# A two-layer block on one core: the first layer's feed-forward run batch by batch among the attention batches

**Profile.** The page is one execution under the profiler, slowest core; times in us unless marked ns, Lnnn a source line. Parts: engine busy times, 40 slices in busy tenths (PEclk is TensorE's granted clock), DMA queues, the critical chain, the costliest instruction groups (busy, mean ns, idle before and its releaser), DMA issues. The chain is left out here.

```text
span 887.7 us, 17573 instructions
## 1 busy us (share of the span) xinstructions
PE 531.0 (60%) x7316; PEld 409.8 (46%) x7316; DVE 570.7 (64%) x1036; ACT 279.6 (31%) x682; POOL 230.8 (26%) x322
## 2 busy tenths in 40 slices
PE   0343752445646499633655745765988672599981
PEld 0232532334434144432544434544665451599981
DVE  6679589659795958577671776256565238378743
ACT  3330242123144344005344052242412232245520
POOL 2000000000000000030582880860681007123444
PEclk9765875775665599865658757776868855699985
DMA  8442050041000100075005004120000052646314
GB/s 317 137 93 51 1 107 0 2 85 23 1 0 13 37 1 0 16 147 126 4 27 120 7 7 98 20 44 7 9 8 11 9 236 71 251 158 220 119 53 126
DMA packets 52064, 61.27 MB, mean 69 GB/s; under 512 B 25408, under 2 KB 45392, under 8 KB 47504
## 3 DMA queue, kind: packets, MB, share of 16 engines
q1 hardware_dynamic: 50176, 55.15, 23.0%
q0 software_dynamic: 1808, 4.99, 1.9%
HBM read 45.24 MB, written 13.63 MB: 66 GB/s over the span
## 5 line engine op out<-in xcount | busy, mean ns | idle before, releaser
L778 PE MATMUL psum<-arena 32*32 32x16 f32 (+20 forms) x5480 | 368.6, 280 | 251.1 <-DVE arena L1417 67.8
L778 PEld LDWEIGHTS psum<-arena 98*32 98x32 bf16 (+7 forms) x5480 | 265.4, 128 | 354.1 <-issue 104.2
L1851 POOL TENSOR_TENSOR arena<-arena 128x31 f32<-128x31 f32 (+15 forms) x124 | 67.5, 544 | 9.7
L1849 POOL TENSOR_TENSOR arena<-arena 128x31 f32<-128x31 f32 (+15 forms) x124 | 64.2, 518 | 9.7
L1206 ACT ACTIVATE arena<-psum 128x512 f32<-128x512 f32 (+1 forms) x48 | 35.4, 737 | 62.8 <-PE psum L778 62.5
L1402 DVE RECIPROCAL arena<-arena 128x512 f32<-128x512 f32 x16 | 53.6, 3353 | 0.5
L1237 ACT ACTIVATE psum<-psum,arena 128x256 f32<-128x256 f32 (+7 forms) x128 | 45.7, 371 | 26.2 <-DVE arena L1478 26.2
L1488 DVE TENSOR_REDUCE arena<-psum 128x2 f32<-128x512 f32 (+1 forms) x48 | 41.4, 862 | 18.6 <-PE psum L778 18.3
L1149 ACT ACTIVATE arena<-arena 128x255 f32<-128x255 f32 x64 | 27.1, 495 | 72.7 <-DVE arena L1380 72.7
L1394 DVE TENSOR_TENSOR_SCAN arena<-arena 128x255 f32<-128x255 f32 x64 | 42.6, 728 | 3.6 <-ACT arena L1149 3.4
L1862 POOL TENSOR_TENSOR fc_second_parts<-arena,fc_first_parts 128x2048 fp32r<-128x2048 f32 x6 | 27.9, 4651 | 64.1 <-ACT fc_first_parts L1305 64.1
(11 more groups left out here) (176 smaller groups left out, 917.9 us busy)
## 6 DMA issues: line engine op xcount, KB each, us to landing
arena<-fc SPq DMA_DIRECT2D x16, 1024.0 KB, 5.7
arena<-parts SPq DMA_DIRECT2D x40, 256.0 KB, 4.5
parts<-arena SPq DMA_DIRECT2D x16, 384.0 KB, 3.2
arena<-parts SPq DMA_DIRECT2D x40, 128.0 KB, 5.4
dispatched<-arena SPq DMA_DIRECT2D x1, 2048.0 KB, 18.4
arena<-arena SPq DMA_DIRECT2D x128, 8.0 KB, 1.8
arena<-dispatched SPq DMA_DIRECT2D x8, 256.0 KB, 3.2
expert_rows<-arena SPq DMA_DIRECT2D x8, 256.0 KB, 2.2
```

Source lines behind the costliest of these rows:

```text
L778: return nc.tensor.matmul(out, lhsT, rhs, start=start, stop=stop)
L1849: link(G_.tensor_tensor(tmp, A3[:, k + 1:BLK, k:k + 1].to_broadcast([P, rows, w]), X3[:, k:k + 1, 0:w].to_broadcast([P, rows, w]), ALU.mult))
L1851: ins = G_.tensor_tensor(X3[:, k + 1:BLK, 0:w], X3[:, k + 1:BLK, 0:w], tmp, ALU.add)
```

**Starting point.**

| | kernel before |
|---|---|
| time, median of 3 | 886.89 us |
| profiled execution: its time / its span | 889.51 us / 887.7 us |
| VectorE (DVE) busy | 570.7 us, 64% |
| TensorE (PE) busy | 531.0 us, 60% |
| ScalarE (ACT) busy | 279.6 us, 31% |
| GpSimd (POOL) busy | 230.8 us, 26% |
| mean granted TensorE clock | 0.731 |

**Computes.**

```python
def _bi_wkv(r, k, v, w, u, time_emb):          # k = v = f
    ek = exp(minimum(k, 30)); ekv = ek * v
    # a = a * decay + ekv_t, b = b * decay + ek_t, forward (nf, df) and backward (nb, db)
    euk = exp(minimum(u + k, 30))
    num = nf + nb - ekv + euk * v
    den = df + db - ek + euk
    return sigmoid(r) * (num / maximum(den, 1e-8)) * (0.8 + 0.2 * tf)

def ternarize(W):                              # W1 1024 x 256, W2 256 x 1024
    delta = 0.05 * max(abs(W)); mask = abs(W) > delta
    return sum(abs(W) * mask) / max(sum(mask), 1) * sign(W) * mask

def ffn0(x):
    h = gelu(x @ ternarize(W1).T + b1)
    y = h @ ternarize(W2).T + b2
    scale = max(abs(y)) / 7 + 1e-8             # over all four batches
    return clip(round(y / scale), -7, 7) * scale

x = x + attention0(wkv(x, f, f, w0, u0))       # 16 heads of 16
x = x + ffn0(wkv(x, f, f, w1, u1))
x = x + attention1(wkv(x, f, f, w2, u2))       # a triangular solve in it
x = x + experts(wkv(x, f, f, w3, u3))          # 8 experts, top 2
```

**Change tried.** The first layer's order is written by a function of its own, `first_layer`. The feed-forward goes by batches of 256 tokens, each batch's `fc1` and `fc2` inside the next batch's attention; VectorE's list may hold a step at another place than the other engines' list. The recurrences go in three pieces (`wkv` with `scale`, `back`, `weigh`), dealt out one by one between the attention's steps. Beside this the division takes one reciprocal of the product of two halves; the ternary sums are found by ScalarE with two `Relu` passes and a `Square` pass; and GpSimd fills one slab of ones at the start of the second layer where it filled three. The hidden and output values of the feed-forward lie in other buffers.

```diff
+def first_layer():
+
+    units = [(0, 2), (1, 0), (0, 3), (1, 1), (2, 0), (2, 1), (1, 2), (3, 0), (2, 2), (1, 3), (3, 1), (2, 3), (3, 2), (3, 3)]
+    stream = [("wkv", *units[0])]
+    for i, unit in enumerate(units):
+        stream += [("wkv", *units[i + 1])] if i + 1 < len(units) else []
+        stream += [("back", *unit), ("weigh", *unit)]
+    stream = iter(stream)
+    order, vector = [], []
+
+    def both(*steps):
+        order.extend(steps)
+        vector.extend(steps)
+
+    def others(*steps):
+        order.extend(steps)
+
+    def vec(*steps):
+        vector.extend(steps)
+
+    def recur(n=1):
+        for _ in range(n):
+            step = next(stream)
+            both(step)
+            if step[0] == "wkv":
+                both(("scale", *step[1:]))
+
+    both(("keys", 0), ("values", 0), ("wkv", 0, 0), ("scale", 0, 0), ("keys", 1), ("back", 0, 0), ("weigh", 0, 0), ("gate", 0, 0))
+    others(("proj", 0, 0))
+    both(("values", 1), ("wkv", 0, 1), ("scale", 0, 1), ("back", 0, 1))
+    vec(("proj", 0, 0))
+    both(("split", 0, 0), ("weigh", 0, 1), ("gate", 0, 1))
+    others(("proj", 0, 1))
+    both(("keys", 2), ("keys", 3), ("values", 2))
+    recur(1)
+    vec(("proj", 0, 1))
+    both(("values", 3), ("largest", 0), ("split", 0, 1), ("scores", 0, 0, 0), ("largest", 1), ("scores", 0, 0, 1))
+    recur(2)
+    both(("scores", 0, 0, 2), ("limit", 0), ("scores", 0, 0, 3), ("minus", 0, 0), ("max", 0, 0))
+    recur(1)
+    both(("ternary", 0), ("limit", 1))
+    recur(1)
+    both(("ternary", 1))
+
+    for b in range(B):
+        nxt, third, last = b + 1 < B, b + 2 < B, b - 1
+        both(("probs", 0, b, 0))
+        if nxt:
+            both(("scores", 0, b + 1, 0))
+        if b:
+            both(("oT", 0, last))
+        recur()
+        both(("probs", 0, b, 1))
+        if nxt:
+            both(("scores", 0, b + 1, 1))
+        if b:
+            others(("wo", 0, last))
+        recur()
+        if b:
+            vec(("wo", 0, last))
+            both(("gate", 1, last))
+        both(("probs", 0, b, 2))
+        if nxt:
+            both(("scores", 0, b + 1, 2))
+        if third:
+            both(("gate", 0, b + 2))
+        recur()
+        both(("probs", 0, b, 3))
+        if nxt:
+            both(("scores", 0, b + 1, 3), ("minus", 0, b + 1))
+        if third:
+            others(("proj", 0, b + 2))
+        recur()
+        if b:
+            others(("fc1", last, 0), ("fc1", last, 1))
+        if nxt:
+            others(("max", 0, b + 1))
+        if b == 0:
+            both(("alpha", 0), ("alpha", 1))
+        recur()
+        if third:
+            vec(("proj", 0, b + 2))
+        both(("pv", 0, b))
+        recur()
+        if third:
+            both(("split", 0, b + 2))
+        if b:
+            others(("fc2", last))
+        others(("otr", 0, b))
+        recur()
+        if b:
+            vec(("fc2", last))
+        vec(("otr", 0, b))
+        recur()
+    last = B - 1
+    both(("oT", 0, last))
+    recur()
+    both(("wo", 0, last), ("gate", 1, last))
+    others(("fc1", last, 0), ("fc1", last, 1), ("fc2", last))
+    for step in stream:
+        both(step)
+        if step[0] == "wkv":
+            both(("scale", *step[1:]))
+    vec(("fc2", last))
+    both(("quant",))
+    return order, vector
...
-    units = [[("wkv", 0, 3), ("scale", 0, 3), ("wkv", 1, 1), ("scale", 1, 1), ("weigh", 0, 3), ("weigh", 1, 1), ("wkv", 2, 0),
-              ("scale", 2, 0), ("largest", 0), ("largest", 1), ("weigh", 2, 0)],
-             [("wkv", 1, 2), ("scale", 1, 2), ("ternary", 0), ("weigh", 1, 2), ("wkv", 2, 1), ("scale", 2, 1), ("weigh", 2, 1)],
-             [("wkv", 1, 3), ("scale", 1, 3), ("ternary", 1), ("weigh", 1, 3), ("wkv", 2, 2), ("scale", 2, 2), ("weigh", 2, 2)],
-             [("wkv", 2, 3), ("scale", 2, 3), ("alpha", 0), ("alpha", 1), ("weigh", 2, 3)]]
-    first = (4, 3, 3, 3)
-    for b in range(B):
-        o += [("probs", 0, b, 0), ("probs", 0, b, 1)]
-        if b + 1 < B:
-            o.append(("scores", 0, b + 1, 0))
-        o += [("probs", 0, b, 2), ("probs", 0, b, 3)]
-        if b + 1 < B:
-            o += [("scores", 0, b + 1, j) for j in range(1, NG)] + [("minus", 0, b + 1), ("max", 0, b + 1)]
-        if b + 2 < B:
-            o += [("gate", 0, b + 2), ("proj", 0, b + 2), ("split", 0, b + 2)]
-        o += [("pv", 0, b)] + units[b][0:first[b]] + [("otr", 0, b)] + units[b][first[b]:first[b] + 1] + [("oT", 0, b), ("wo", 0, b), ("gate", 1, b)]
-        o += units[b][first[b] + 1:]
-
-    o += [("wkv", 3, 0), ("scale", 3, 0), ("wkv", 3, 1), ("scale", 3, 1)]
-    o += [("fc1", 0, m) for m in range(MT)] + [("weigh", 3, 0), ("weigh", 3, 1)]
-    o += [("fc1", 1, m) for m in range(MT)] + [("wkv", 3, 2), ("scale", 3, 2), ("wkv", 3, 3), ("scale", 3, 3), ("weigh", 3, 2)]
-    o += [("fc2", 0, 0), ("fc2", 0, 1), ("weigh", 3, 3), ("fc2", 1, 0), ("fc2", 1, 1), ("quant",)]
+    o = first_layer()[0]
...
-DVE_ORDER = lag(ORDER)
+DVE_ORDER = lag(first_layer()[1] + ORDER[len(first_layer()[0]):])
...
-        hid = v3(take(MT * N, at=r1), MT)
-        ffn = v3(take(CT * N, at=r1 + MT * N), CT)
...
+        hid = v3(tern_flat, MT)
+        ffn = [v3(f[:, 0:CT * T], CT) for f in (take(CT * T, at=r1 + 5 * (H * T // 2) + QT * H * 32), vflat[1], vflat[2],
+                                                otok.rearrange("p t c -> p (t c)"))]
...
                 elif kind == "fc1":
-                    _, h, m = step
+                    _, b, half = step
                     if i == 0:
-                        pe.wait_ge(gated, NUMBER["gate", 1, B - 1] + 1)
                         pe.wait_ge(tern_ready, 2)
+                    pe.wait_ge(gated, NUMBER["gate", 1, b] + 1)
                     slot = acquire(step)
-                    for ci in range(CT):
-                        last = mm(big(slot, 0), w1[:, ci, m * P:(m + 1) * P], G[1][:, ci, h * 512:(h + 1) * 512],
-                                  ci == 0, ci == CT - 1)
+                    out = wide(slot).rearrange("p a (m t) -> p (a m) t", m=2)
+                    for mm_ in range(MT // 2):
+                        m = half * (MT // 2) + mm_
+                        for ci in range(CT):
+                            last = mm(out[:, mm_, :], w1[:, ci, m * P:(m + 1) * P], G[1][:, ci, bt(b)], ci == 0, ci == CT - 1)
                     wrote(step, last)
...
                 elif kind == "fc2":
-                    _, h, c = step
-                    for m in (MT - 2, MT - 1):
-                        wait_done(pe, ("fc1", h, m), "act")
+                    b = step[1]
+                    for half in range(2):
+                        wait_done(pe, ("fc1", b, half), "act")
                     slot = acquire(step)
-                    for m in range(MT):
-                        last = mm(big(slot, 0), w2[:, m, c * P:(c + 1) * P], hid[:, m, h * 512:(h + 1) * 512],
-                                  m == 0, m == MT - 1)
...
+                elif kind == "limit":
+                    i = step[1]
+                    w_ = (w1, w2)[i]
+                    act.wait_ge(tern_lim, i + 1)
+                    if i:
+                        act.wait_ge(tern_abs, i)
+                    for k, sign in enumerate((1.0, -1.0)):
+                        A(tern_tmp(i), w_, ACT.Relu, bias=limit(i, 1), scale=sign, accum_out=tern_part(i, k)).then_inc(tern_above, 1)
+                        act.wait_ge(tern_above, 2 * i + k + 1)
                 elif kind == "ternary":
                     i = step[1]
-                    w_ = (w1, w2)[i]
-
-
                     act.wait_ge(tern_cnt, i + 1)
-                    A(tern_tmp(i), w_, ACT.Square, accum_out=small[:, 43 + 2 * i:44 + 2 * i]).then_inc(tern_abs, 1)
+                    A(tern_tmp(i), (w1, w2)[i], ACT.Square, accum_out=tern_part(i, 2)).then_inc(tern_abs, 1)
...
+                    _, b, half = step
+                    slot = filled(step)
+                    if half == 0:
+                        if b:
+                            wait_pe(act, ("fc2", b - 1))
+                        else:
+                            act.wait_ge(tern_ready, 2)
+                            act.wait_ge(tern_abs, 2)
+                    out = wide(slot).rearrange("p a (m t) -> p (a m) t", m=2)
+                    for mm_ in range(MT // 2):
+                        m = half * (MT // 2) + mm_
+                        ins = A(hid[:, m, :], out[:, mm_, :], ACT.Gelu, bias=col["b1"][:, m:m + 1], scale=small[:, 56:57])
+                        if mm_ < MT // 2 - 1:
+                            step_(ins)
+                        else:
+                            give_back(step, ins)
...
+                    b = step[1]
+                    slot = filled(step)
+                    if b:
+                        wait_pe(act, ("pv", 0, b) if b < B - 1 else ("oT", 0, b))
+                    for c in range(CT):
+                        ins = A(ffn[b][:, c, :], big(slot, 0)[:, c * T:(c + 1) * T], ACT.Identity,
```

(127 more changed lines are left out.)

10 lines of the change are left out of this document (removed).

**Predicted.** TensorE and VectorE were taken to limit the first layer in turns; about 254 us of VectorE work plus 60 idle ended it near 315 us, 47 earlier. 886.9 - 45 = 842 us; predicted 843, range 822 to 870.

**Effect.** Change in run time: -4.3%.

The changed kernel takes 846.68 us, median of 4 (845.57 to 849.04), beside 886.07 us for the kernel before on the same chip: a ratio of 0.9567, 95% interval 0.9526 to 0.9608, or 39.4 us less. The profiled execution took 847.45 us with a span of 845.6 us.

A forecast was written before the change was run, and what follows sets the result against it.

The forecast's parts named there:

- The mechanism: First layer: feed-forward poured into the attention stretch, recurrences cut to stand in VectorE's waits; faster by over 1%, chance 0.88.
- the forecast's sum: Whole kernel: 886.9 - 45 = 842 us, from a first layer 47 us earlier and a few us less of fills.
- a few from the fills: Second layer: follows unchanged, except for a few us less of fills by GpSimd.
- VectorE's work: Up to the first layer's end: 271.76 us of work before, then about 254.
- 0.7 us less in each unit: Division: 3.353 us reciprocal becomes about 1.68, plus multiplies of 0.35 and 0.63; 11 us over 16 units.
- 60 us of idle time: VectorE, first layer: idle time left for start-up, last feed-forward batch and queued attention products; layer ends near 315 us.
- 165 to 219 us: TensorE, attention stretch: 111 us plus the feed-forward's 54 to 108 by the clock, beside roughly 200 of VectorE.
- the lower bound: TensorE, attention stretch: 165 us, from 111 us of its attention work and 54 of feed-forward.
- The strong case on the other side: Attention stretch: four 27 us waits behind half-clock feed-forward, plus eight table loads, give all back, 895 us; slower 0.05.

**Why the prediction was right, and where its terms were off.**

The forecast was 843 us and the kernel took 846.7, where the kernel before took 886.1. The mechanism came as forecast: the feed-forward's products ran inside the attention batches and the cut recurrences stood in VectorE's waits. That the number came so near is in part luck. The first layer ended 36.4 us earlier and not 47; but the forecast's sum took off only 45 us, where its own terms, 47 us and a few from the fills, make about 50.

**The main cause.** About half of the gain, 20 of 39 us, comes from the new order, and from its two parts together: the feed-forward inside the next batch's attention, and the recurrences in single pieces. Each part was undone alone, and both together; the cheaper division, ternary sums and fills stayed (medians in us, and in brackets the ratio to the kernel before as timed beside each):

| | pieces one by one | three pieces together |
|---|---|---|
| feed-forward inside the attention | 846.7 (0.957) | 874.6 (0.986) |
| feed-forward behind it | 865.6 (0.977) | 866.9 (0.982) |

The kernel before took 882.8 us beside the kernel with neither part and 886.1 to 886.5 beside the other three, so the ratios compare better than the medians. The interval with both parts, 0.9526 to 0.9608, lies clear of the other three. These overlap one another (0.9706 to 0.9831 with the pieces alone, 0.9788 to 0.993 with the overlap alone, 0.9751 to 0.9883 with neither), so neither part alone is shown to gain or to lose anything.

With the overlap and whole units (three pieces together) the products that used to run alone at the end were inside, but VectorE, the engine with the most work, stood idle longer for scores (30.1 us in all) and for feed-forward values (22.3 us), where the changed kernel has 15.9 and 10.4. Its work is the same in both, 255 us; these two waits grew by 26.1 us, and the layer ended 26.5 us later, at 352.2 us in place of 325.7. So the overlap paid here where VectorE's list held other work between a step that starts a round trip (the parts of queries and keys, 16 us before the scores come back) and the step that needs its result. One thing was not separated: when the feed-forward was moved behind, its four recurrences went with it, so that the attention loop also had less work to fill its waits with.

The Trainium skill's page "Perfetto Trace Analysis", section "Optimization Strategy", says that a kernel whose most contended engine changes over time may be improved by interleaving its regimes. The runs here agree where the recurrences stood in single pieces, 846.7 us interleaved against 865.6; with whole units interleaving is not shown to bring anything, 874.6 against 866.9.

**The other half is only partly taken apart.** From 866.9 us, with both parts of the order undone, putting the full reciprocal and three fills back led to 874.5: 7.6 us by the medians, 5 by the ratios, with intervals that overlap. Put back alone in the changed kernel, the full reciprocal led to 853.8 us and the three fills to 851.8, again with overlapping intervals. The last 11 us or so up to the kernel before were not tried apart: they hold the order of the first steps and the ternary sums, for which a product and a copy for each of two matrices, 7.0 us of VectorE's work in the kernel before, went:

```profile
L1553 DVE SCALAR_TENSOR_TENSOR arena<-arena 128x2048 f32<-128x2048 f32 x2 | 4.6, 2291 | 0.1
...
L1555 DVE COPY arena<-arena 128x2048 f32<-128x2048 f32 x2 | 2.5, 1226 | 0.1
```

**VectorE's work: right in sum, with some luck.** Forecast were about 254 us up to the layer's end, from 271.8; the trace shows 254.8. Within it the division was over-rated: 0.7 us less in each unit was forecast, and 3.35 - (1.75 + 0.42 + 0.69) = 0.49 us was measured. Each of the three new steps takes 0.06 to 0.07 us more than was allowed: the reciprocal of half the columns 1.75 us and not 1.68, the half product 0.42 and not 0.35, the last product 0.69 and not 0.63. Division and ternary sums make 7.9 + 7.0 = 14.9 us of the 17 us that went; the other 2 us were not forecast and made up for most of the miss.

**Idle time: the step that was mis-sized.** 60 us of idle time was allowed in the layer, without a split, for the start-up, the last batch's feed-forward, and attention products that queue behind feed-forward ones; that put the layer's end near 315 us. It was 71 us, and the layer ended at 325.7. Beside the kernel before, 11 us more lie in the start-up: by the start of the first attention batch, at 107.9 us in place of 88.0, VectorE had been idle for 33 us and had been for 22 before. Two waits, 11.0 and 9.4 us, are for steps of ScalarE that needed no projection but stood behind the copies of the projections in its own list. No run moved these steps, so what they cost the layer is not shown. From 108 us to the end 38 us of idle time are left, 15.9 of them for scores and 10.4 for feed-forward values.

**TensorE was less loaded than feared.** 165 to 219 us were forecast for the attention stretch with the feed-forward in it; the changed kernel has 135.67 + 15.76 = 151.4 us from 88 us to the layer's end. Even the lower bound was too high: it kept the attention's 111 us, which were measured at a granted clock of 0.66, and the clock now was 0.79 up to 306 us and 0.93 behind. The strong case on the other side, each of four batches' products held up by 27 us of feed-forward at the half clock, and eight loads of ScalarE's function tables, did not come: VectorE's longest single wait for scores in the layer was 6.4 us, the last batch's two stretches of products took 8.6 and 7.1 us, and the table loads around the feed-forward's steps were seven, of 1.28 us each. (Four waits of 27 us make 108 us, so the 895 us named for this case do not follow from its terms.) How much of the gain the higher clock carries is not separated. It does not carry all of it: with the feed-forward behind the attention, the attention stretch still had 0.74, above the 0.66 of the kernel before, and the time was 865.6 us.

**The second layer.** A few us were forecast from fewer fills; from the layer's end to the experts it took 6.1 us less. Three fills again lengthen three VectorE steps from 3.4 to 5.8 us in all, so 2.4 us of it are theirs; the rest is no more than this stage varies by (363.4 to 368.9 us among the kernels with one fill).

**What to carry to other kernels.**

When two stages are limited by different engines, running one inside the other may pay only if the engine with the most work has, where it starts a round trip, a piece of independent work before the step that needs the answer. Cut that work into pieces, place them there, and test the order and the cutting together, as either alone may bring nothing. An engine's in-order list makes a ready step wait behind one that isn't: in the start-up here, steps that needed no product stood behind copies that waited for one, and VectorE sat idle for 20 us. Size what is left idle by stage, start-up included, and not as one allowance.

**What was not expected of the hardware.**

A VectorE `tensor_scalar` of 128 x 512 f32 takes 0.42 to 0.49 us by itself and 1.80 to 1.99 us beside GpSimd's fills of about 1.95 us each (5.85 us for three); three such steps met three fills, and with one such fill and one other, of 1.11 us, it was 1.80, 1.14 and 0.49 us. A `tensor_tensor` of 0.69 us, alone or beside a fill, does not change. The Trainium skill's page "SBUF — State Buffer", section "Who interferes with whom", says that GpSimd and a `tensor_scalar` in a two-port mode share one pair of ports, which the first to come holds for its whole instruction; the trace agrees as far as it shows: with the two fills each fill started first, and the VectorE step beside it ended 0.3 us after it.

The reciprocal's time does not halve with its columns: 3353 ns for 512 and 1753 ns for 256, so 1600 ns for 256 columns more, 6.25 ns each, beside 153 ns that every one has. The short ones of the kernel before lie near this line: 352 ns for 32 columns, 178 for 4 and 164 for 1, where it gives 353, 178 and 159.
